# The expert FFN's products placed inside the router's attention, with their outputs kept in DRAM

**Trace summary.** One profiled execution on the slowest core, in us unless ns is written; L12 is line 12 of the kernel. 1 busy time (PEld: TensorE's weight loads), 2 busy tenths in 40 slices (PEclk: granted clock), 3 DMA queues, 4 the chain that ended last, 5 costly groups with the idle time before them and its releaser, 6 DMA issues. The chain is left out here.

```text
span 5643.7 us, 67535 instructions
## 1 busy us (share of the span) xinstructions
PE 4120.9 (73%) x16628; PEld 2880.0 (51%) x16628; DVE 3802.4 (67%) x7840; ACT 1354.2 (24%) x5370; POOL 1899.6 (34%) x1964
## 2 busy tenths in 40 slices
PE   3676466578777768677887776778776785777798
PEld 3443343345545546545555543555554564666576
DVE  8899889578888854558888865888887322333222
ACT  0333033122222212112222211222221222222222
POOL 0000000055665500135556521655653005774000
PEclk9766566777787778787777777777777885555899
DMA  0211021255555600045555543555555002011000
GB/s 22 68 60 37 22 68 38 67 158 156 157 161 154 144 12 0 11 148 156 156 154 158 153 94 112 160 154 156 158 157 124 9 0 42 10 10 6 1 0 23
DMA packets 184277, 490.36 MB, mean 87 GB/s; under 512 B 48449, under 2 KB 69324, under 8 KB 183439
## 3 DMA queue, kind: packets, MB, share of 16 engines
q0 software_dynamic: 128512, 387.54, 25.7%
q1 hardware_dynamic: 55427, 98.88, 5.9%
HBM read 456.46 MB, written 29.80 MB: 86 GB/s over the span
## 5 line engine op out<-in xcount | busy, mean ns | idle before, releaser
L834 POOL DMA_INDIRECT G_x<-table,idx x1464 | 1486.2, 1015 | 1805.0 <-POOLq L88 845.3
L859 PE MATMUL bank<-G_x,E_x 128*125 128x264 f32 x2928 | 1030.2, 486 | 184.4 <-DVE agg L989 177.9
L859 PEld LDWEIGHTS bank<-G_x,E_x 128*125 128x125 f32 x2928 | 683.7, 240 | 423.4 <-issue 267.3
L851 PE MATMUL bank<-ktab,ET_x 125*128 x1464 | 605.4, 504 | 75.0 <-ACT ET_x L1047 44.5
L914 DVE TENSOR_TENSOR prod_x<-G_x,bank 128x512 f32<-128x512 f32 x732 | 496.8, 679 | 217.7 <-DMA G_x<-table,idx 191.5
L979 DVE TENSOR_TENSOR G_x<-G_x 128x512 f32<-128x512 f32 x732 | 497.5, 680 | 0.0
L921 DVE TENSOR_REDUCE score_x<-prod_x 128x16 f32<-128x512 f32 x732 | 493.3, 674 | 1.0
L1758 POOL DMA_INDIRECT G_r<-rtable,idx_f x356 | 361.0, 1014 | 258.7 <-POOLq L88 150.5
L1047 ACT COPY ET_x<-bank 125x128 f32<-125x128 f32 x732 | 191.2, 261 | 961.2 <-PE bank L844 950.7
L851 PEld LDWEIGHTS bank<-ktab,ET_x 125*128 125x128 f32 x1464 | 296.6, 251 | 150.9 <-issue 133.5
L989 DVE TENSOR_TENSOR agg<-agg,bank 125x264 f32 x732 | 302.6, 413 | 93.1 <-issue 74.0
(11 more groups left out here) (527 smaller groups left out, 7067.0 us busy)
## 6 DMA issues: line engine op xcount, KB each, us to landing
G_x<-table,idx POOLq DMA_INDIRECT x1464, 3.7
table<-out_t SPq DMA_DIRECT2D x75, 224.0 KB
b_r_e<-edge_rows_e SPq DMA_DIRECT2D x21, 610.4 KB
b_code_e<-edge_rows_e SPq DMA_DIRECT2D x42, 273.4 KB
b_r_f<-edge_rows_f SPq DMA_DIRECT2D x14, 610.4 KB
b_code_f<-edge_rows_f SPq DMA_DIRECT2D x28, 273.4 KB
G_r<-rtable,idx_f POOLq DMA_INDIRECT x356, 2.4
park<-H SPq DMA_DIRECT2D x2, 2800.0 KB
```

The source lines that it names most:

```text
L834: pool.indirect_dma_start(G[:, n % RING, i, 0:ROW], None, table, bass.IndirectOffsetOnAxis(ap=idx[:, W * n + i:W * n + i + 1], axis=0)).th ...
L851: pe.matmul(kx[n % 2][:, 0:D], ET[:, n % 2, :], ktab[:, bass.ds(at, 1), :].rearrange("p o n -> p (o n)"), start=True, stop=True).then_inc( ...
L859: mm = pe.matmul(out_bank[n % 2][0:P, 0:ZC], E[:, n % ERING, :], G[:, n % RING, i, D:CELL], start=(i == 0), stop=(i == W - 1))
```

**Timings so far.**

| what | value |
|---|---|
| median of 3 runs | 5644.58 us (5643.63 to 5650.3) |
| profiled execution: time, span | 5645.44 us, 5643.7 us |
| TensorE, VectorE, ScalarE, GpSimd busy | 4120.9, 3802.4, 1354.2, 1899.6 us |
| router's attention | about 4700 to 5215 us |
| one step of it (first score addition to the next, 4919.76 to 4942.05) | 22.3 us |
| gates, then first operation of the expert FFN | 5254.79 us |
| last addition to `X`, start of the store | 5628.76 us, 5630.14 us |

**Task.**

```python
h = (x_flat @ W_gat).reshape(M, HEADS, NUM_EXPERTS)           # 4 heads, 4 experts
e = leaky_relu(a_src[src] + a_dst[dst], 0.2)
ee = exp(e - segment_max(e, dst)[dst])
alpha = ee / (segment_sum(ee, dst)[dst] + 1e-16)
agg = segment_sum(h[src] * alpha[:, :, None], dst) + b_gat
scores = _layernorm(agg, ln_gamma, ln_beta).reshape(M, HEADS, NUM_EXPERTS).mean(1)
topk_s, topk_i = top_k(scores, 2)
w = softmax(topk_s)
for ei in range(NUM_EXPERTS):                                 # x is layer-normalised
    g = where(topk_i == ei, w, 0.0).sum(-1)
    hh = gelu(x @ W1[ei] + b1[ei])                            # 256 -> 512
    out = out + g[..., None] * (hh @ W2[ei] + b2[ei])         # 512 -> 256
```

**Change tried.** The up and down products of the 20 pairs of group and expert are cut into nine parts each (four up, five down), 180 in all, and TensorE runs one part at every chunk of the router's attention, ahead of that chunk's `spread`. The transposed features come from `HT`, which the phase that makes the router's table now keeps whole. ScalarE's Gelu follows in the same loop, and its exponentials of a step move together to chunk 5. VectorE adds the bias at six fixed points of a step into a ring of four tiles, and SyncE writes each tile to a DRAM tensor of 3125 rows of 1024 numbers (12.8 MB). To free three banks of PSUM, `kx`, `out_bank` and `small` lose their second buffer or share a bank, and the waits follow: `back` now waits for the sums of the step before, `spread` at chunk 0 for the scores of the step before. Up products have two banks, down products one. The old FFN phase and the store are replaced by `combine_phase`: it reads the rows back group by group, adds gate times row to `X`, and stores each group when it is done.

```diff
-    kx, et_bank, out_bank, st_bank, small = bank[0:2], bank[2], bank[3:5], bank[5:7], bank[7]
+    kx, et_bank, down_bank = bank[0], bank[1], bank[7]
+    out_bank, small = bank[2], bank[2][:, 256:288]
+    st_bank, up_bank = bank[3:5], bank[5:7]
+    mid = sb(nc, ctx, "mid_x", [128, weights.M, GN])
+    y = sb(nc, ctx, "y_x", [P, YRING, D])
+    up_mm, up_out, down_mm, y_ok = (c.sem(f"y_{x}") for x in ("up", "mid", "down", "plus"))
+    kept = [c.sem(f"y_kept{r}") for r in range(YRING)]
+    UNITS, UP, PARTS = T // GT * RE, 2 * weights.M, weights.M + GT
+    downs = [u * GT + k for u in range(UNITS) for k in range(GT)]
+
+    def at_step(j, i):
+        return (FIRST[j] if j < NS else NCH + (j - NS) * SB) + i
+
+    def length(j):
+        return SIZE[j] if j < NS else SB
+
+    def down_by(n):
+
+        u, k = divmod(min(n, UNITS * PARTS - 1), PARTS)
+        return u * GT + max(0, k - weights.M + 1)
...
+        def keep_rows(lo, hi):
+            for d in range(lo, hi):
+                u, k = divmod(d, GT)
+                t, e = (u // RE) * GT + k, u % RE
+                sp.wait_ge(y_ok, d + 1)
+                for r0, r1 in DMA_ROWS:
+                    sp.dma_start(ydram[t * P + r0:t * P + r1, e * D:(e + 1) * D], y[r0:r1, d % YRING, :]).then_inc(kept[d % YRING], 16)
...
+            keep_rows(down_by(at_step(j, -1)) if j else 0, down_by(at_step(j, SIZE[j] - 1)))
+        keep_rows(down_by(NCH - 1), len(downs))
...
         def spread(n):
             j, i = n // SB, n % SB
             pe.wait_ge(s_et, n + 1)
-            if i == 0 and j >= 2:
-                pe.wait_ge(s_sc, 4 * (j - 2) + 1)
+            if i == 0 and j >= 1:
+                pe.wait_ge(s_sc, 4 * (j - 1) + 1)
             at = pe.value_load(tile_of[0:1, n:n + 1], min_val=0, max_val=T - 1)
-            pe.matmul(kx[j % 2][:, i * RH:(i + 1) * RH], ET[:, n % 2, :], adst[:, bass.ds(at, 1), :].rearrange("p o n -> p (o n)"),
+            pe.matmul(kx[:, i * RH:(i + 1) * RH], ET[:, n % 2, :], adst[:, bass.ds(at, 1), :].rearrange("p o n -> p (o n)"),
...
         def gather(j):
             pe.wait_ge(s_msg, j + 1)
-            if j >= 2:
-                pe.wait_ge(s_agg, end(j - 2))
+            pe.wait_ge(s_sub, j + 1)
+            if j >= 1:
+                pe.wait_ge(s_agg, end(j - 1))
+                pe.wait_ge(s_resc, j)
...
             pe.wait_ge(s_top, j + 1)
             if j >= 1:
                 pe.wait_ge(s_sub, j)
+                pe.wait_ge(s_agg, end(j - 1))
...
+        def up(u, m):
+            lo_t = (u // RE) * GN
+            for s, (lo, hi) in enumerate(SPLIT):
+                q = UP * u + 2 * m + s
+                if q >= 2:
+                    pe.wait_ge(up_out, q - 1)
+                for k in range(KD):
+                    mm = pe.matmul(up_bank[q % 2][:, 0:hi - lo], weights.w1[:, k, u % RE, m * 128:(m + 1) * 128],
+                                   ht[:, k, lo_t + lo:lo_t + hi], start=(k == 0), stop=(k == KD - 1))
+                mm.then_inc(up_mm, 1)
+
+        def down(u, k):
+            d = u * GT + k
+            pe.wait_ge(up_out, UP * (u + 1))
+            if d >= 1:
+                pe.wait_ge(y_ok, d)
+            for m in range(weights.M):
+                mm = pe.matmul(down_bank[0:P, 0:D], mid[:, m, k * P:(k + 1) * P], weights.w2[:, u % RE, m, :],
+                               start=(m == 0), stop=(m == weights.M - 1))
+            mm.then_inc(down_mm, 1)
+
+        def expert(n):
+            u, k = divmod(n, PARTS)
+            if k < weights.M:
+                up(u, k)
+            else:
+                down(u, k - weights.M)
+
         turn(0)
         for j in range(NS + 2):
-            size = SIZE[j] if j < NS else SB
+            size = length(j)
             chain = 1 <= j <= NS
             for i in range(size):
-                n = j * SB + i
+                n = at_step(j, i)
                 if n + 1 < NCH:
                     turn(n + 1)
+                if n < UNITS * PARTS:
+                    expert(n)
                 if n < NCH:
                     spread(n)
                 if chain and i == 0:
...
                     gather(j - 2)
                 if chain and i == min(4, size - 1):
                     back(j - 1)
-                if chain and j >= 2 and i == min(5, size - 1):
+                if chain and j >= 2 and i == min(6, size - 1):
                     fade_row(j - 1)
-                if chain and j >= 2 and i == min(6, size - 1):
+                if chain and j >= 2 and i == min(7, size - 1):
                     fade_rows(j - 1)
...
+        def plus_up_to(j, i):
+            while added[0] < down_by(at_step(j, min(i, length(j) - 1))):
+                d = added[0]
+                dve.wait_ge(down_mm, d + 1)
+                if d >= YRING:
+                    dve.wait_ge(kept[d % YRING], 32 * (d // YRING))
+                dve.tensor_tensor(y[:, d % YRING, :], down_bank[0:P, 0:D], weights.b2[:, (d // GT) % RE, :], ALU.add).then_inc(y_ok, 1)
+                added[0] += 1
+
         for j in range(NS + 2):
             if 1 <= j <= NS:
                 scores(j - 1)
             if j >= 2:
                 message(j - 2)
+            plus_up_to(j, 0)
             if 1 <= j <= NS:
                 forward(j - 1)
+            plus_up_to(j, 1)
+            if 1 <= j <= NS:
                 backward(j - 1)
             if j >= 2:
                 collect(j - 2)
+            plus_up_to(j, 3)
             if 1 <= j <= NS:
                 shift(j - 1)
-                if j >= 2:
-                    rescale(j - 1)
+            plus_up_to(j, 6)
+            if 2 <= j <= NS:
+                rescale(j - 1)
+            plus_up_to(j, 7)
...
-        def weights(j):
+        def fade_weights(j):
+            if j:
+                fading(j)
             act.wait_ge(s_sub, j + 1)
...
+        def middle(n):
+            u, m = divmod(n, PARTS)
+            for s, (lo, hi) in enumerate(SPLIT):
+                q = UP * u + 2 * m + s
+                act.wait_ge(up_mm, q + 1)
+                if u:
+                    act.wait_ge(down_mm, GT * u)
+                act.activation(mid[:, m, lo:hi], up_bank[q % 2][:, 0:hi - lo], ACT.Gelu,
+                               bias=weights.b1[:, u % RE, m:m + 1]).then_inc(up_out, 1)
...
+                if chain and i == min(5, size - 1):
+                    fade_weights(j - 1)
+                if n < UNITS * PARTS and n % PARTS < weights.M:
+                    middle(n)
+                if chain and j >= 2 and i == min(6, size - 1):
                     fade_out(j - 1)
-                if chain and i == min(6, size - 1):
-                    weights(j - 1)
...
+def combine_phase(nc, c, ctx, x, ydram, gate, gated, out):
+
+    y = sb(nc, ctx, "y_c", [P, 2, GT, RE * D])
+    arrived = [c.sem(f"c_in{b}") for b in range(2)]
+    done, stored = c.sem("c_done"), c.sem("c_out")
+
+    def sync(sp):
+        def fetch(g):
+            if g >= 2:
+                sp.wait_ge(done, GT * RE * (g - 1))
+            for j in range(GT):
+                t = g * GT + j
+                for r0, r1 in DMA_ROWS:
+                    sp.dma_start(y[r0:r1, g % 2, j, :], ydram[t * P + r0:t * P + r1, :]).then_inc(arrived[g % 2], 16)
+
+        fetch(0)
+        for g in range(G):
+            if g + 1 < G:
+                fetch(g + 1)
+            sp.wait_ge(done, GT * RE * (g + 1))
+            for r0, r1 in DMA_ROWS:
+                sp.dma_start(out.rearrange("(t p) d -> p t d", p=P)[r0:r1, g * GT:(g + 1) * GT, :],
+                             x[r0:r1, g * GT:(g + 1) * GT, :]).then_inc(stored, 16)
+        sp.wait_ge(stored, 32 * G)
+
+    def vector(dve):
+        n = 0
+        gated(dve)
+        for g in range(G):
+            dve.wait_ge(arrived[g % 2], 32 * GT * (g // 2 + 1))
+            for e in range(RE):
+                for j in range(GT):
+                    t = g * GT + j
+                    if e:
+                        dve.wait_ge(done, n - GT + 1)
+                    dve.scalar_tensor_tensor(out=x[:, t, :], in0=y[:, g % 2, j, e * D:(e + 1) * D], scalar=gate[:, t * RE + e:t * RE + e + 1],
+                                             in1=x[:, t, :], op0=ALU.mult, op1=ALU.add).then_inc(done, 1)
+                    n += 1
+
+    return dict(sync=sync, vector=vector)
...
-            H = sb(nc, g, "Hr", [P, T, D])
+            HT = sb(nc, g, "HT", [128, KD, N])
             weights = FfnWeights(nc, c, g, "_x", a["L1_ffn_W1"], a["L1_ffn_b1"], a["L1_ffn_W2"], a["L1_ffn_b2"], RE, 512)
             with ExitStack() as e:
                 adst = sb(nc, e, "adst", [P, T, RH])
                 with ExitStack() as f:
+                    H = sb(nc, f, "Hr", [P, T, D])
                     norm = Norm(nc, c, f, "r", X, H)
-                    run_block(nc, c, norm.phase(), route_table_phase(nc, c, f, H, a, rtable, adst, ident, bank, norm.ready),
```

(54 more changed lines are left out.)

**Forecast.** No engine was full: a chain between engines set the router's attention, TensorE alone the expert FFN. 5644 - 389 + 65 + 225 = 5545 us, plus 15 for half-clock stretches, gave 5560 us, range 5450 to 5690.

**Outcome.** The kernel now needs 1.7% less time.

The kernel takes 5546.63 us (median of 8 runs, 5538.46 to 5555.7) against 5646.08 us before: a ratio of 0.9825, 95% interval 0.9814 to 0.9836. In the traces the span falls from 5643.7 to 5548.6 us, by 95.1 us.

A forecast was written before the change was run, and what follows sets the result against it.

The forecast's parts named there:

- Off the end 389 us, on again 65: End of the program: the expert FFN's 389 us go; a combination with first load and last store adds some 65 us.
- 324: End of the program: us left after the combination's cost, which the attention stage may lose again, breaking even at 37 us a step.
- The router's step grows from 22.3 to 32 or 33 us, 225 us in all: Router's attention: a step of eight chunks lengthens to 32 to 33 us, the stage to 725 us, 225 more than before.
- some 8 us, in gaps: Router's attention: TensorE is not filled without gaps, beyond its 24 to 25 us in a step of 32 to 33 us.
- The clock rises: TensorE in the router's attention: expected to leave the half clock; some stretches at half clock add 15 us.
- the 5890 us given for that case: Router's attention: clock stays at half, a step is 48 us of TensorE alone, kernel about 5890 us; slower overall given 0.12.
- 24 to 25 us of TensorE in a step: Router's attention: 15.4 us of expert products at full clock plus the router's own, perhaps 9 us at full.
- The rest of the step is waiting for the single down bank, which VectorE empties between its own pieces: Router's attention: one bank for down products leaves TensorE gaps; one VectorE piece, eight additions, spans 7.4 us.

**Why the prediction was right, and where its parts were off.**

Main cause, as measured: the kernel is 1.75% faster because the experts' products leave the end of the program, where they, the start of their phase and the store took 389 us, for the router's attention, which grows by only 229 us, and the combination that replaces them takes 58 us. TensorE's work on them is cheap there for two reasons: the engine leaves the half clock, which shortens the router's own products, and idle time is filled. With the products' TensorE work alone added to the rearranged router, without Gelu, bias and writing behind it, the granted clock went from 0.50 to 0.93 and a step of eight chunks from 24.97 to 27.11 us, although the work is 15.4 us a step by the durations of the old phase. By an estimate from busy and idle time, some 7 of the 15.4 us came from the shorter products, some 6 from idle time (8.5 us a step without the work, 2.2 us with it), and 2 us lengthened the step.

- **Off the end 389 us, on again 65.** Right. The combination took 58.4 us; from the last score addition of the router to the end of the program it is 330.0 us less, where the prediction had 324.
- **The router's step grows from 22.3 to 32 or 33 us, 225 us in all.** Right: 32.72 us, 229.3 us in 22 steps. The two parts of that sum missed in opposite directions: the prediction had 24 to 25 us of TensorE and the rest, some 8 us, in gaps; measured are 27.4 us busy and 5.3 us idle. That the sum came out so close is in part luck.
- **The clock rises.** Right, with a share at half: 0.50 before, 0.83 to 0.91 after, in stretches of 100 us. The reason given for it does not hold. It was that in the graph layers the clock stays at 1.00 with TensorE busy 2.22 of 4 us, and that was read from one stretch of 4 us. In the stretches of 4 us around it, from 1500 to 1572 us of the kernel before, the clock lies between 0.50 and 1.00; from 1560 to 1564 us it is 0.50, with TensorE busy 2.72 us. So the row did not carry the forecast, and that the clock rose was, by that reason, luck. That the higher clock makes room is seen twice. From 4700 us to the end, TensorE was idle for 207 us before and 219 us after, but busy for 736 us before and 629 us after. And in the rearranged router with the experts' products still behind it, three products that nobody reads at every chunk instead of one made a step of 25.62 instead of 25.99 us, at clock 0.88 instead of 0.54. No run has the experts' products in the router with the clock at half; the 5890 us given for that case stay an estimate.
- **24 to 25 us of TensorE in a step.** Right for the work alone, where 24.9 of 27.11 us were busy; too low for the kernel itself, with 27.4 of 32.72 us at a mean clock of 0.87.
- **The rest of the step is waiting for the single down bank, which VectorE empties between its own pieces.** Right in kind, but only a part: of 110.7 us in which TensorE stood idle from 4720 to 5400 us, 50.8 us were waits for that bank and 27.4 us waits for the output of Gelu. Emptying it once more, in the middle of the eight additions, took 1.88 us off the step and brought 5516.59 us. The step of the argument that failed is that this was the only price named. The change also made ScalarE load two tables a step; with Relu in place of Gelu, which needs no such loads, the step was 1.62 us shorter. And the router's new layout, with the second banks given up, was worth nothing in the prediction's sum and cost 2.67 us a step when it alone was changed (5713.68 us). How much of that is left in the kernel after is open: the wait that stands out with the layout alone, 103.9 us, is 1.6 us there.

In the order in which the runs build it up, the 10.42 us by which the step grew are 2.67 for the layout, 2.14 for TensorE's work, and 5.61 for what ScalarE and VectorE do behind it, of which the extra emptying of the bank and Relu in place of Gelu account for up to 3.50. These two were not combined in one run, so whether they add up, and where the remaining 2 us lie, is open; so is the price of the layout at the higher clock.

**What to carry to other kernels.**

A stage in which TensorE is busy most of the time at half clock can have more room than its busy share says: work moved into it can be paid for in part by the shorter time of what is already there. Whether the clock rises has to be tried, as one product more at every chunk left it at 0.54 here and three brought 0.88. What has then to be priced is less the products (2.14 us a step here) than their followers (5.61 us), above all a bank with one buffer that another engine empties at fixed points of its program, and the buffers that the stage itself gives up. Spread these points so that the gaps between them are short before judging the move by its first time.

**What the runs showed of the hardware.**

In the kernel after, a long wait cost TensorE twice. From the timeline, these are two of the down parts, of eight instructions each, the last one ahead of the longest wait for the down bank and the one behind it:

```profile
5121.23 1.89 PE L1866 MATMUL bank<-w_x,mid_x 128*125 128x256 f32 x8
...
5130.04 3.75 PE L1866 MATMUL bank<-w_x,mid_x 128*125 128x256 f32 x8 [6.58 <-DVE y_x L1996]
```

The first takes 1.89 us at granted clock 1.00 (from 5121.23 to 5123.12 us); the other, after 6.58 us of waiting, takes 3.75 us at clock 0.50 (from 5130.04 to 5133.79 us). All eight waits for this bank of 4.5 us or more between 4720 and 5400 us are followed by 3.74 or 3.75 us for the same work, those of 1.7 us or less by 1.96 us. With one more emptying in the middle of the eight additions no wait for it is longer than 2.2 us, though some parts still take up to 3.74 us; the mean clock from 4720 to 5400 us is then 0.89 instead of 0.87.

The other surprise is work that nobody needs: in the rearranged router, three unread products instead of one at every chunk left the step no longer (25.62 and 25.99 us), with the clock at 0.88 and 0.54.
